# Where the softmax maxima are turned and copied in an eight-core attention and expert kernel: one row piece later, and one copy from another queue

## The chip, the cores and the metric

The kernel runs on the 8 cores of one Trainium2 chip. The metric is device time in microseconds (us) of the slowest core, from one launch to its end. A core has a matrix engine (TensorE, PE in the profile, its weight loads PEld), VectorE (DVE), ScalarE (ACT), GpSimd (POOL) and SyncE (SP, used here only to issue DMAs).

## The reference

The input is x, 4 x 1024 x 128. Four residual blocks follow each other, each with a layer norm ahead of it:

- an RWKV time mix (a scan over time) and its channel mix;
- a mixture of 8 experts with the two best of each token, 128 -> 256 -> 128;
- causal attention with 16 heads of width 8 and a relative bias that is interpolated from a 32 x 32 grid per head;
- the same mixture of experts again, with the same weights.

What matters for the change is the attention:

```python
attn = jnp.einsum('bhnd,bhmd->bhnm', q, k) * scale + rel[None]
attn = jnp.where(mask, -jnp.inf, attn)
attn = jax.nn.softmax(attn, axis=-1)      # subtracts each row's maximum
out = jnp.einsum('bhnm,bhmd->bhnd', attn, v)
```

## The kernel before

**Split.** Two cores share one batch. Each does the time mix, the channel mix and the first experts for all 1024 tokens, then attention and the second experts for its own four blocks of 128 query rows. The attention lasts from about 136 to 231 us of the profile.

**Groups.** The 16 heads are taken four at a time, the own queries in two halves (lower 256, upper 256), so there are 8 groups, `u` = 0 to 7, lower half first. "The second group" is u = 1, "the fifth group" u = 4, and so on. Each group goes through two passes:

- *Maxima pass.* TensorE makes scores with the queries as rows, in one PSUM bank at a time (a "row piece", kind `piece`, matmuls of line 1287). VectorE takes each row's maximum from the bank (lines 1369 and 1372). A lower group has 6 pieces, an upper group 14. After a group's last piece, VectorE splits the negated maxima into two bf16 parts (`dve_max_part`, lines 1423 to 1429; `part` 0, 1, 2). TensorE then transposes them into a bank (kind `max`, line 1293, "turned"), ScalarE copies the 8 x 256 result from PSUM to SBUF (line 1439), and a DMA of 4 KB writes it into rows 110 and 111 of the group's query operand `QL` (line 1245). An upper group needs a second DMA, into `QU`.
- *Score pass.* TensorE makes scores again, now transposed, with those rows included, so that the maximum is subtracted by the matmul itself (kind `scores`, line 1317, with the mask by line 1321). Each unit has two halves a and b; after b, ScalarE takes the exponential of both banks (line 1452). The product with the values follows (kind `pv`, line 1334), then `copy_out` (ScalarE, line 1468), `turn_out` (TensorE line 1345, VectorE lines 1398 and 1401).

**The order** is made by a small planner at build time (lines 998 to 1056). It writes one list of events, and each engine's stream is that list with the events of other engines left out, so each engine runs its items strictly in the list's order. Pieces are put in a few units ahead of the scores that need them. The parts of a group come behind the first and second piece after its last one; `max` comes four pieces behind its last one:

```python
turn_at = at + 2 + MAX_LATER      # MAX_LATER = 2; at is the number of the group's last piece
```

The last group has no such piece left; its `max` is put in elsewhere (`late_maxima`), by a rule of its own.

**Banks.** Pieces, `max` and some others are numbered in order, and item number n uses one of three banks by n mod 3. TensorE must wait until item n - 3 has been read: by VectorE for a piece, by ScalarE's copy for a `max`.

**Waits at the scores.** The first unit of group u waits for that group's 4 KB DMA (both DMAs for an upper group). Each unit n waits for exponential n - 2. First units are numbers 0, 3, 6, 9, 12, 19, 26 and 33 for groups 0 to 7.

**DMA queues.** All the 4 KB copies are issued by SyncE (function `sp_maxima`, lines 1241 to 1245), in a fixed order with the rest of its work: maxima 0, six copies of 128 KB of the second half's keys (line 1213), maxima 1, six copies of 64 KB of the second half's queries into `QU` (line 1224), then maxima 2 to 7. GpSimd issues six more copies of 64 KB (line 1224, into `QL`) at about the same time. The first piece of the fifth group waits for all of these queries and keys.

In the event list the places that matter are, before the change (a number after # is the bank item):

```text
u=2: piece3.3#26  max2#27  s3a  piece3.4#28  piece3.5#29  s3b
u=3: piece4.3#33  max3#34  s5a  piece4.4#35  s5b
u=4: piece5.3#50  max4#51  s10b  pv2.1  copy_out2  piece5.4#52  piece5.5#53 ... s12a
u=5: piece6.3#66  max5#67  s15b  pv4.0  turn_out3#68  piece6.4#69  s16a
u=6: piece7.3#84  max6#85  s22b  pv5.0  turn_out4#86  piece7.4#87  s23a
```

Of the kernel before, what the change touches and what calls it, by code (L numbers as in the profile page):

```python
# [100 lines left out]
def build(nc, x, w, out):  # L101
    with ExitStack() as ctx:
# [31 lines left out]
        for group, fields in PACKED.items():  # L134
# [4 lines left out]
            at = 0  # L139
# [64 lines left out]
        def tile(t, c, first=0):  # L204
            return t[:, first + c * TC:first + (c + 1) * TC]
# [10 lines left out]
        def load_packed(e, g):  # L216
            rows = S if g == "rel" else P
            dst = c_rel[0:S] if g == "rel" else cst[g][:, :]
            e.dma_start(dst, w[g][0:rows]).then_inc(s_c[g], 16)
# [779 lines left out]
        MAX_LATER = 2  # L999
# [8 lines left out]
        def make_pieces(upto):  # L1008

            while made[0] < min(upto, len(pieces)):  # L1010
                n = made[0]
                events.extend((kind, 0, arg) for kind, arg in entry.get(n, ()))
                events.append(("piece", *pieces[n]))
                made[0] += 1
                final = made[0] == len(pieces)
                for u, at in enumerate(last_piece):
                    for i in range(PARTS):
                        if n == at + 1 + i // 2 or final and at + 1 + i // 2 > n:
                            events.append(("part", u, i))
                    turn_at = at + 2 + MAX_LATER  # L1020
                    if n == turn_at:
                        events.append(("max", u, 0))
                    elif final and turn_at > n:
                        late_maxima.append(u)
# [65 lines left out]
        def sp_attention_early(e):  # L1090

            ln3.wait_normed(e, NT)
            e.wait_ge(w1_split, 2)
            e.wait_ge(w2_split, 2)
            keys = KK[REL0:REL0 + KEY_ROWS, :, :, :].rearrange("p a b n -> p (a b) n")
            e.dma_start(keys, w["key_rows"].unsqueeze(1).to_broadcast([KEY_ROWS, NH, T])).then_inc(A["key_rows"], 16)
            mask_rows(e, QL, 0, NOWN, A["mask_rows"])
            for g in range(HG - 1):
                sp_lower_bias(e, g)

        def sp_lower_bias(e, g):
            e.wait_ge(rel_done, g + 1)
            for p in range(3):
                e.dma_start(QL[rel_rows[p], g, :, :], REL3[g][0:SW * HG, p, :]).then_inc(A["rel_ld" if g else "rel0_ld"], 16)
# [39 lines left out]
        def act_keys(e, h, ps=k_first, made=(A["k_mm"], 1)):  # L1144
            e.wait_ge(*made)
            e.activation(K3[h][0], ps, ACT.Identity, bias=vec(BK)).then_inc(A["k_hi"], 1)
# [17 lines left out]
        def act_queries(e, h, ps=q_first, made=(A["q_mm"], 1)):  # L1164
            if h == 0:
                e.wait_ge(A["bqs"], 1)
            e.wait_ge(*made)
            e.activation(Q3[h][:, 0, :], ps[:, 0:HQ], ACT.Identity, bias=bqs, scale=SCALE)
            e.activation(QF[h], ps[:, 0:HQ], ACT.Identity, bias=bqs, scale=SCALE).then_inc(A["q_f32"], 1)
# [19 lines left out]
        def act_values(e, h):  # L1189

            e.wait_ge(A["prep"], 1)
            e.wait_ge(A["v_mm"], h + 1)
            for i in range(NB // HALVES):
                b = h * NB // HALVES + i
                dst = VS[:, :, b * HG * VW:(b + 1) * HG * VW].rearrange("p g (j w) -> p g j w", w=VW)[:, :, :, 0:D]
                src = PVB[:, i * P:(i + 1) * P].rearrange("p (g j d) -> p g j d", g=HG, j=HG)
                ins = e.activation(dst, src, ACT.Copy)
            ins.then_inc(A["vs"], 1)
# [4 lines left out]
        def sp_keys(e, h):  # L1203
            if h == 0:
                e.wait_ge(A["key_rows"], 16)
            for p in range(3):
                if p == 0:
                    e.wait_ge(A["k_hi"], h + 1)
                else:
                    e.wait_ge(A["k_split"], 3 * h + p + 1)  # L1210
                for r in [r for r in range(TERMS) if K_PARTS[r] == p]:
                    dst = KK[r:QK_ROWS:TERMS].rearrange("p a b n -> p (a b) n")[:, :, h * CH:(h + 1) * CH]
                    e.dma_start(dst, K3[h][p]).then_inc(A["k_ld"], 16)

        def lower_queries(h):
            return QL[:, :, :, h * HQ:(h + 1) * HQ]
# [17 lines left out]
        def sp_queries(e):  # L1234
            query_rows(e, 0, 1, lower_queries(0), A["q2_ld"])

        def sp_upper_queries(e):
            for p in range(3):
                query_rows(e, 1, p, QU, A["u_ld"])

        def sp_maxima(e, u):
            half, g = GROUPS[u]
            e.wait_ge(A["mxt"], u + 1)
            for dst in (lower_queries(half)[MAX0:ROWS, g], QU[MAX0:ROWS, g])[:1 + half]:
                e.dma_start(dst, MXT[u % 2][0:NMAX, :]).then_inc(nm_ld[u], 16)
# [187 lines left out]
        def act_attention(e, items):  # L1433
            for kind, u, arg, no in items:
                if kind == "max":
                    if u >= 2:
                        e.wait_ge(nm_ld[u - 2], 16 * (1 + GROUPS[u - 2][0]))
                    e.wait_ge(A["ready"], no + 1)
                    e.activation(MXT[u % 2][0:NMAX, :], bank[bank_of[no]].bitcast(BF16)[0:NMAX, 0:HQ], ACT.Copy)\
                        .then_inc(A["mxt"], 1)  # L1440
                elif kind == "keys":
                    act_keys(e, arg, bank[bank_of[no]], (A["ready"], no + 1))
                elif kind == "queries":
                    act_queries(e, arg, bank[bank_of[no]], (A["ready"], no + 1))
                elif kind == "values":
                    act_values(e, arg)
                elif kind == "scores" and arg[1] == 1:
                    n = arg[0]
                    e.wait_ge(A["scores"], 2 * (n + 1))
                    if n >= NPR:  # L1450
                        e.wait_ge(A["pv"], pack_no[UNITS[n - NPR][:2]] + 1)
                    e.activation(PR[n % NPR], s_ps[n % 2][:, :, :], ACT.Exp).then_inc(A["exps"], 1)  # L1452
                elif kind == "own_norm" and arg == 0:
                    ln5.act_square(e, 0)
                elif kind == "own_norm":
                    ln5.act_scale(e, 0)
                elif kind == "own_gates" and arg == 0:
                    f2.act_hi(e, 0)
                elif kind == "own_exp":
                    f2.act_gate_exp(e, 0)  # L1460
                elif kind == "copy_out":
                    half = GROUPS[u][0]
                    e.wait_ge(A["pv"], pack_no[u, len(PACKS[half]) - 1] + 1)
                    if u == 0:
                        e.wait_ge(A["own_x"], 3)
                    if u >= 2:
                        e.wait_ge(A["ready"], item_of["turn_out", u - 2, 0] + 1)
                    e.activation(OS[u % 2], PVB[:, 0:HQ], ACT.Copy).then_inc(A["os"], 1)
# [38 lines left out]
        @block.sync  # L1507
        def _(e):
            e.dma_start(tile(X, 0), tile(x, 0)).then_inc(s_x[0], 16)
            load_packed(e, "first")  # L1510
            for c in range(1, NT):
                e.dma_start(tile(X, c), tile(x, c)).then_inc(s_x[c], 16)
            load_packed(e, "tm")
            load_packed(e, "f")
            e.dma_start(w1_raw, w["W1"]).then_inc(s_w1, 16)
            load_packed(e, "cm")
            load_packed(e, "rel")
            e.dma_start(w2_raw, w["W2"]).then_inc(s_w2, 16)
            for g in ("bits", "at"):
                load_packed(e, g)  # L1520
            sp_attention_early(e)
            sp_keys(e, 0)
            sp_queries(e)
            sp_lower_bias(e, HG - 1)
            sp_upper_bias(e)
            sp_maxima(e, 0)
            sp_keys(e, 1)
            sp_maxima(e, 1)
            sp_upper_queries(e)
            for u in range(2, len(GROUPS)):  # L1530
                sp_maxima(e, u)
            for c in range(NOWN // TC):
                e.wait_ge(f2.added, f2.q0 + c + 1)
                e.dma_start(tile(out, c), tile(XO, c)).then_inc(stored, 16)
            e.wait_ge(stored, 16 * (NOWN // TC))
# [256 lines left out]
```

## Time and profile before

| what | value |
|---|---|
| median of 3 runs | 263.31 us (262.67 to 273.46) |
| the profiled execution's own time | 263.46 us |
| its span, slowest core (core 5) | 261.4 us |
| PE busy in that span | 225.9 us (86%) |
| DVE busy | 197.0 us (75%) |
| ACT busy | 168.4 us (64%) |
| POOL busy | 59.2 us (23%) |

The profile shows the slowest core of one execution. The span runs from its first to its last instruction; the device time has 2.1 us around it. Times below count from the span's start.

### The profile page before, as it was taken

To read this page: it belongs to the slowest core of one execution; us is meant where nothing else is said; L and a number is where in the kernel's file an instruction comes from. 1 tells how busy PE (TensorE), PEld (TensorE's weight loads), DVE (VectorE), ACT (ScalarE), POOL (GpSimd) and SP (SyncE) were. 2 spreads that over 40 slices of the span, in tenths; PEclk is the share of its full clock that TensorE was granted. 3 is DMA by queue.
4 is the path that set the end of the run, shared out by engine and by line. 5 is a ranking of instruction groups with operands and counts; after the bars stand their busy time and mean duration, and the time that the engine had idled before them with its cause. 6 is when DMAs were issued, how large, how long until landed. Compare 5 with 4: busy or idle time off the path is not lost.

```text
span 261.4 us, 4355 instructions; the slowest of 8 cores (258.4 to 261.4 us)
## 1 busy us (share of the span) xinstructions
PE 225.9 (86%) x1478; PEld 156.0 (60%) x1478; DVE 197.0 (75%) x490; ACT 168.4 (64%) x298; POOL 59.2 (23%) x70
## 2 busy tenths in 40 slices
PE   2799678789699999999778576999899989999895
PEld 1466355658586776767544244555354556778894
DVE  0675899863864989898897898898887734378985
ACT  3677938596476785598641445555565689687683
POOL 1013174652322001699500063000000001001000
PEclk9997958799799999999999999999999999999999
DMA  5980000000000008811451054000000000000001
GB/s 111 318 278 0 1 1 3 0 0 0 0 3 0 1 0 94 229 45 43 132 135 51 14 143 100 3 0 5 4 0 3 2 5 0 4 0 3 0 0 43
DMA packets 8938, 11.59 MB, mean 44 GB/s; under 512 B 932, under 2 KB 7108, under 8 KB 8660
## 3 DMA queue, kind: packets, MB, share of 16 engines
q1 hardware_dynamic: 8172, 10.65, 15.6%
q0 software_dynamic: 336, 0.46, 0.8%
q8 instruction: 12, 0.20, 0.3%
q10 hardware_dynamic: 408, 0.20, 0.3%
q14 instruction: 10, 0.08, 0.1%
HBM read 6.77 MB, written 0.26 MB: 27 GB/s over the span
## 4 chain that ended last, share of the span: by engine, by line
PE 54%; DVE 20%; ACT 11%; issue 8%; DMA 6%; SPq 0%; DVEq 0%; ACTq 0%
PE pair L1334 7%; PE pair L1317 6%; PE pair L1287 5%; DVE work L838 4%; PE pair L408 3%; PE pair L808 3%; PE pair L615 3%; PE pair L809 3%; PE pair L810 3%; DVE gated_lo L856 2%; PE pair L879 2%; DMA QL<-work 2%; DVE work L1369 2%; PE pair L880 2%; PE pair L886 2%
## 5 line engine op out<-in xcount | busy, mean ns | idle before, releaser
L1452 ACT ACTIVATE under_gated<-pair 128x1024 f32<-128x1024 f32 x40 | 40.3, 1023 | 19.7 <-PE pair L1317 19.5
L828 ACT ACTIVATE work<-pair,c_f 128x512 f32<-128x512 f32 (+1 forms) x64 | 33.3, 576 | 11.3 <-DVE work L838 7.3
L1369 DVE CUSTOM_DVE_ANT_0 work<-pair,c_at 128x512 bf16<-128x512 f32 (+1 forms) x64 | 32.6, 553 | 7.0 <-PE pair L1287 6.2
L838 DVE TENSOR_TENSOR work<-work,pair 128x1024 f32<-128x1024 f32 (+1 forms) x32 | 30.5, 952 | 5.1 <-PE pair L819 3.2
L808 PE MATMUL pair<-h_hi,w_hi 128*128 128x512 f32 (+1 forms) x64 | 24.1, 377 | 1.0 <-ACT work L828 1.0
L1287 PE MATMUL pair<-KK,QL 110*128 110x512 bf16 (+1 forms) x64 | 20.0, 356 | 4.0 <-DVE work L1369 2.8
L845 ACT ACTIVATE gated_hi<-work 128x1024 fp32r<-128x1024 f32 x16 | 16.9, 1059 | 9.7 <-PE pair L886 5.5
L1317 PE MATMUL pair<-QL,KK 112*128 112x256 bf16 (+1 forms) x128 | 22.0, 260 | 0.9 <-DMA QL<-work 0.9
L1334 PE MATMUL pair<-under_gated,VS 128*32 128x256 f32 (+1 forms) x384 | 22.3, 350 | 0.1
L809 PE MATMUL pair<-h_lo,w_hi 128*128 128x512 f32 (+1 forms) x64 | 21.6, 337 | 0.0
L810 PE MATMUL pair<-h_hi,w_lo 128*128 128x512 f32 (+1 forms) x64 | 21.6, 337 | 0.0
L1372 DVE TENSOR_REDUCE work<-pair 128x1 f32<-128x512 f32 x32 | 20.4, 683 | 1.4 <-PE pair L1287 1.4
L856 DVE TENSOR_TENSOR gated_lo<-work,gated_hi 128x1024 fp32r<-128x1024 f32 x16 | 21.3, 1338 | 0.1
L688 POOL TENSOR_TENSOR h_lo<-H,h_hi 128x256 fp32r<-128x256 f32 x2 | 1.9, 943 | 78.8 <-ACT h_hi L684 78.8
L408 PE MATMUL pair<-H,KK 128*128 128x256 f32 x48 | 17.1, 529 | 0.0
L408 PEld LDWEIGHTS pair<-H,KK 128*128 128x128 f32 x48 | 13.2, 280 | 4.4 <-issue 1.0
L808 PEld LDWEIGHTS pair<-h_hi,w_hi 128*128 128x128 f32 x64 | 12.1, 189 | 4.6 <-ACT work L828 1.5
L879 PE MATMUL pair<-gated_hi,w_hi 128*128 128x512 f32 x32 | 14.2, 443 | 0.7 <-ACT gated_hi L845 0.6
L1317 PEld LDWEIGHTS pair<-QL,KK 112*128 112x128 bf16 x128 | 11.5, 98 | 5.0 <-DMA QL<-work 1.1
L1334 PEld LDWEIGHTS pair<-under_gated,VS 128*32 128x32 f32 x384 | 9.8, 109 | 7.3 <-issue 3.2
L1321 PE MATMUL pair<-c_bits 128*128 128x128 bf16 x64 | 13.2, 219 | 0.0
L1287 PEld LDWEIGHTS pair<-KK,QL 110*128 110x128 bf16 x64 | 5.9, 98 | 11.9 <-DVE work L1369 6.0
(209 smaller groups left out, 532.9 us busy)
## 6 DMA issues: line engine op xcount, KB each, us to landing
QL<-in_W SPq DMA_DIRECT2D x2, 1024.0 KB, 10.1
KK<-in_key_rows SPq DMA_DIRECT2D x1, 2048.0 KB, 17.0
KK<-under_h SPq DMA_DIRECT2D x12, 128.0 KB
QL<-under_own_gated SPq DMA_DIRECT2D x12, 80.0 KB
c_at<-in_at SPq DMA_DIRECT2D x1, 641.0 KB, 13.2
c_cm<-in_cm SPq DMA_DIRECT2D x1, 640.0 KB, 9.6
X<-in_x SPq DMA_DIRECT2D x4, 128.0 KB, 4.3
QU<-under_own_gated SPq DMA_DIRECT2D x12, 40.0 KB
```

Of the source, the lines that this page charges most:

```text
L408: last = e.matmul(ps, self.WM[:, m, half, :], src, start=(half == 0), stop=(half == 1), skip_group_check=True)
L808: e.matmul(ps[:, k, :], w1_hi[:, ex, ks], h_hi[:, at], start=True, stop=False)
L809: e.matmul(ps[:, k, :], w1_hi[:, ex, ks], h_lo[:, at], start=False, stop=False)
L810: m = e.matmul(ps[:, k, :], w1_lo[:, ex, ks], h_hi[:, at], start=False, stop=True)
L828: ins = e.activation(self.room.r[s % 2][:, k, :], self.z_ps[s % 2][:, k, :], ACT.Relu, bias=at_col["b1"][:, ex * HB + k:ex * HB + k + 1])
L838: e.tensor_tensor(self.room.gated[s % 2], self.room.r[s % 2], self.g_ps.unsqueeze(1).to_broadcast([P, HB, self.width]), ALU.mult).then_inc ...
L856: e.tensor_tensor(self.room.lo[:, s % NHG], self.room.gated[s % 2], self.room.hi[:, s % NHG].bitcast(F32), ALU.subtract).then_inc(made, 1)
L1287: m = e.matmul(bk[:, c0:c0 + n], query_columns(half, g, j, k0 >= CH, slot * P, P)[0:MAX0], KK[0:MAX0, g, j, k0:k0 + n], start=True, stop=T ...
L1317: m = e.matmul(ps[:, c0:c0 + n], KK[0:ROWS, g, j, kb * P:(kb + 1) * P], query_columns(half, g, j, kb >= 4, q0, n)[0:ROWS], start=True, sto ...
L1334: m = e.matmul(PVB[32 * j:32 * j + 32, q0:q0 + n], VS[:, g, v0:v0 + 32], PR[unit_no[u, arg, i] % NPR][:, b, c0:c0 + n], start=(kb == 0), s ...
L1369: ins = e.tensor_tensor_reduce(dump[no % 2][i][:, 0:n], bk[:, c0:c0 + n], at_col["mask"][:, CH - n:], 1.0, 1e8 * NEG, ALU.add, ALU.max, dst)
L1452: e.activation(PR[n % NPR], s_ps[n % 2][:, :, :], ACT.Exp).then_inc(A["exps"], 1)
```

## The change

Two edits. The `max` of groups 2 to 6 comes one piece later in the event list (group 7 keeps its place, since it has no piece left for either rule). The second group's 4 KB DMA is issued by ScalarE right behind its own PSUM copy, and is gone from SyncE's list, where the queries' copies now follow the keys' directly.

```diff
-                    turn_at = at + 2 + MAX_LATER
+                    turn_at = at + 2 + MAX_LATER + (u >= 2)
                     if n == turn_at:
                         events.append(("max", u, 0))
...
-        def sp_maxima(e, u):
+        def copy_maxima(e, u):
             half, g = GROUPS[u]
             e.wait_ge(A["mxt"], u + 1)
             for dst in (lower_queries(half)[MAX0:ROWS, g], QU[MAX0:ROWS, g])[:1 + half]:
...
                     e.activation(MXT[u % 2][0:NMAX, :], bank[bank_of[no]].bitcast(BF16)[0:NMAX, 0:HQ], ACT.Copy)\
                         .then_inc(A["mxt"], 1)
+                    if u == 1:
+                        copy_maxima(e, u)
...
-            sp_maxima(e, 0)
+            copy_maxima(e, 0)
             sp_keys(e, 1)
-            sp_maxima(e, 1)
             sp_upper_queries(e)
             for u in range(2, len(GROUPS)):
-                sp_maxima(e, u)
+                copy_maxima(e, u)
```

By the planner's rule the list then reads at those places:

```text
u=2: piece3.3#26  s3a  piece3.4#27  max2#28  piece3.5#29  s3b
u=3: piece4.3#33  s5a  piece4.4#34  max3#35  s5b
u=4: piece5.3#50  s10b  pv2.1  copy_out2  piece5.4#51  max4#52  piece5.5#53 ... s12a
u=5: piece6.3#66  s15b  pv4.0  turn_out3#67  piece6.4#68  max5#69  s16a
u=6: piece7.3#84  s22b  pv5.0  turn_out4#85  piece7.4#86  max6#87  s23a
```

## Rows read from the trace of the kernel before

**Rows 1.** The cores: span and mean granted TensorE clock of the slowest.
```profile
core 5: 261.4 us, clock 0.967
```

**Rows 2.** Windows: length, busy us of PE, PEld, DVE, ACT, POOL; clock; DMA share; GB/s.
```profile
160.00:176.00 16.00, 14.77 (x167) 8.77 (x167) 13.60 (x48) 8.46 (x11) 0.00 (x0) 1.00 0.07 17
176.00:192.00 16.00, 14.95 (x153) 7.36 (x152) 13.91 (x38) 9.20 (x12) 0.00 (x0) 1.00 0.01 4
192.00:214.00 22.00, 20.66 (x230) 12.13 (x227) 14.91 (x52) 13.55 (x19) 0.00 (x0) 1.00 0.01 2
```

**Rows 3.** Timeline around the second group's first scores: start, length, [idle before <- releaser].
```profile
158.26 0.38 PE L1287 MATMUL pair<-KK,QL 110*128 110x512 bf16 x1
...
159.35 0.16 DVE L1429 SCALAR_TENSOR_TENSOR work<-work 128x8 bf16<-128x8 f32 x1
...
159.66 0.27 PE L1293 MATMUL pair<-c_bits,work 128*8 128x128 bf16 x2 [1.01 <-DVE work L1429]
...
160.82 0.28 PE L1317 MATMUL pair<-QL,KK 112*128 112x256 bf16 x1 [0.89 <-DMA QL<-work]
...
161.53 0.42 DVE L1369 CUSTOM_DVE_ANT_0 work<-pair,c_at 128x256 bf16<-128x256 f32 x1 [0.80 <-PE pair L1287]
```

**Rows 4.** Timeline, the second group's PSUM copy, ACT's next work, and SP's issues around it.
```profile
149.23 3.94 SPq L1213 DMA_DIRECT2D KK<-under_h  x6
...
154.88 0.37 ACT L1439 ACTIVATE work<-pair 8x256 bf16<-8x256 bf16 x1 [0.73 <-PE pair L1293]
...
155.27 1.02 ACT L1452 ACTIVATE under_gated<-pair 128x1024 f32<-128x1024 f32 x1
155.28 0.68 SPq L1245 DMA_DIRECT2D QL<-work  x1
...
156.00 3.91 SPq L1224 DMA_DIRECT2D QU<-c_cm  x6
...
157.33 2.15 ACT L1452 ACTIVATE under_gated<-pair 128x1024 f32<-128x1024 f32 x2 [1.04 <-PE pair L1317]
```

**Rows 5.** Timeline at the fourth, sixth and seventh groups' turns, VectorE and TensorE.
```profile
165.25 3.68 DVE L1372 TENSOR_REDUCE work<-pair 128x1 f32<-128x512 f32 x6 [0.24 <-PE pair L1287]
...
186.68 0.27 PE L1293 MATMUL pair<-c_bits,work 128*8 128x128 bf16 x2 [0.65 <-DVE work L1429]
...
188.69 0.21 DVE L1398 RECIPROCAL work<-pair 128x8 f32<-128x8 f32 x1 [0.95 <-PE pair L1345]
...
201.89 0.21 DVE L1398 RECIPROCAL work<-pair 128x8 f32<-128x8 f32 x1 [0.95 <-PE pair L1345]
```

**Rows 6.** The tile QL, copies issued from ScalarE: ns min/median/max of the issue.
```profile
L1224 ACTq DMA_DIRECT2D QL<-c_tm x3: 628/665/1082, 125.5 to 127.2; - x3
```

**Rows 7.** Timeline around the fifth group's turn, copy and first scores.
```profile
176.03 0.28 PE L1293 MATMUL pair<-c_bits,work 128*8 128x128 bf16 x2
...
176.40 0.37 ACT L1439 ACTIVATE work<-pair 8x256 bf16<-8x256 bf16 x1 [1.33 <-PE pair L1293]
...
176.73 1.02 ACT L1452 ACTIVATE under_gated<-pair 128x1024 f32<-128x1024 f32 x1
...
177.46 0.61 SPq L1245 DMA_DIRECT2D QU<-work  x1
177.63 2.48 DVE L1372 TENSOR_REDUCE work<-pair 128x1 f32<-128x512 f32 x4 [0.53 <-PE pair L1287]
...
177.65 0.38 ACT L1468 ACTIVATE X<-pair 128x256 f32<-128x256 f32 x1
...
179.21 0.39 PE L1317 MATMUL pair<-QL,KK 112*128 112x256 bf16 x2
```

**Rows 8.** Window in which the fifth group's second 4 KB copy moves.
```profile
178.60:179.00 0.40, 0.36 (x5) 0.03 (x1) 0.40 (x2) 0.25 (x1) 0.00 (x0) 1.00 0.04 10
```

**Rows 9.** DMA issues by source: size of each, median us from issue to landing.
```profile
QL<-c_cm POOLq DMA_DIRECT2D x6, 64.0 KB, 4.4
```

**Rows 10.** Timeline of core 0, the fifth group's first piece.
```profile
162.27 0.38 PE L1287 MATMUL pair<-KK,QL 110*128 110x512 bf16 x1 [0.24 <-DMA QU<-c_cm]
```

## The prediction

> **What bounds the kernel now.** I looked at the cores first [rows 1]: the slowest spans 261.4 us. The change touches only the attention, so I read that by stage [rows 2]. From 160 to 214 us TensorE is busy 50.38 of 54 us, at the full granted clock, and VectorE 42.42. Neither is full. They hand each other banks, and one waits where the other is late. So the question is not what the edited instructions cost, as none is added or removed, but which gaps close and which open. I then read the timeline around each of the five turns that move.
>
> The third group's turn has two gaps in a row [rows 3]. The last piece in front of it starts at 158.26. The turn waits for VectorE's split (159.35 + 0.16) and starts at 159.66, after 1.01 us of TensorE idle. Behind it the second group's first scores wait until 160.82 for the 4 KB copy, 0.89 idle. VectorE runs dry too, 0.80 us before 161.53. That copy was issued at 155.28 [rows 4], so it took 160.82 - 155.28 = 5.5 us: it stands in SyncE's queue behind six copies of 128 KB issued from 149.23.
>
> At the turns of the sixth and seventh groups (u = 5, 6) TensorE again waits for the split, 0.65 us each, and what stands behind it (a product with the values and an output turn) comes late for VectorE, which idles 0.95 us each time (188.69, 201.89) [rows 5]; the turn's row stands once, for the sixth, and the seventh's is like it.
>
> **The change part by part.** The sum is made against the profiled execution's own 263.46 us (261.4 span and 2.1 around it). The median of the runs is 263.31, 0.15 lower, and I take that off at the end.
>
> *The second group's copy on ScalarE's queue.* ScalarE's copy ends at 154.88 + 0.37 = 155.25; the wait for it and the issue follow. An issue from ScalarE took 0.63 to 1.08 us, median 0.67 [rows 6]. What is queued behind it is the exponential at 155.27 (1.02 us), which would start at 155.9 to 156.4 and end at 156.9 to 157.4. The next exponential starts only at 157.33, after 1.04 us idle for TensorE [rows 4]. So the idle time hides 0.67 fully and 1.08 but for some 0.1. I take 0; without that cover it would be 0.67 once. How late does the data land? Bounds: an idle queue takes about 1.4 us (the copy issued at 177.46 moves by 179.00, [rows 7, 8]); a third queue that shares the DMA engines with this same backlog lands 64 KB in 4.4 us [rows 9]. So it lands between 156.7 and 159.7. I take 157.5, about 2.2 us, since 4 KB is a sixteenth of 64, nearer to the small row.
>
> *SyncE's queries.* They no longer wait for the second group's maxima at 155.28, but follow the keys, whose last issue ends at 149.23 + 3.94 = 153.2. They are issued some 2.8 us earlier and share the DMA engines with the 4 KB copy, which is in the bounds above. They can remove a wait at the fifth group's first piece (0.24 us on core 0, [rows 10]). On the slowest core I count nothing for it.
>
> *The third group's turn.* With the data there at 157.5, the first scores of the second group start right behind the piece, at about 158.5 instead of 160.82. The next piece waits only for its bank, until about 159.5, when VectorE ends its split and goes on with pieces at 0.61 us each (six in 3.68, [rows 5]). The turn (0.27) waits for the bank that VectorE frees behind the first of these, at about 160.1, the last piece follows at 160.85, and the second half of the unit comes at about 161.1, where it now stands at 161.5. VectorE gets its piece at about 160.8 instead of 161.53, but is then dry until the fifth group's first piece, 0.4 earlier than now. I take 0.4 us saved; the bounds are 0 and 1.9 (both gaps).
>
> *The fourth group's turn.* Behind it VectorE takes six pieces without a gap (165.25, 3.68 us [rows 5]), so an earlier TensorE gains nothing. 0 here, bounds 0 and the 0.24 idle in front of those six.
>
> *The fifth group's turn.* Here a wait is added. In the event list the turn falls behind s10b, pv2.1 and copy_out2. On TensorE that is good: s10b moves up by the 0.28 of the transposes, and VectorE's 0.53 idle before 177.63 shrinks by about as much. But ScalarE runs in the list's order too. Its PSUM copy, now at 176.40, gets behind the exponential (176.73, 1.02 us) and copy_out (177.65, 0.38) [rows 7]. The exponential starts 0.3 earlier, at 176.43; copy_out starts 0.92 behind it, as now (177.65 - 176.73), at 177.35; the PSUM copy follows 0.38 later, at 177.73. That is 1.33 later than now. Both 4 KB DMAs shift with it: the second now goes out at 177.46 and is there at about 178.85 (1.4 us; the window it moves in ends at 179.00 [rows 8]), so then at 180.2. The scores that need it start at 179.21 now [rows 7] and would be ready at 178.95. **They wait about 1.2 us for a DMA that costs nothing today**, and start at 180.2, 1.0 later than now. VectorE, with work in hand, loses less, about 0.6. Bounds: -0.5 (landing hidden, VectorE's gap closed) and 1.0.
>
> *The turns of the sixth and seventh groups.* The turn leaves the front of the product with the values. TensorE's 0.65 and the 0.27 of the transposes no longer precede it, so VectorE's output turn comes as soon as VectorE is free: each 0.95 idle goes. Their own DMAs come later by some 1.5 us, but their first scores (units 19 and 26) stand four units behind, with three exponentials of 1.02 us at least in between, where the fifth group's stand two behind. So nothing waits. On VectorE 0.95 each; on TensorE about 0.7, since the turn still has to be done in front of the next unit. Bounds for each: 0.3 and 0.95.
>
> *Sum.* By VectorE: -0.4 + 0.6 - 0.95 - 0.95 = -1.7. By TensorE, which carries the end after 204 us: what the fifth group costs (1.0) is regained at the sixth, since VectorE, only 0.6 late, is served there 0.95 sooner: -0.2 in place of +1.0. Then -0.7 at the seventh and -0.4 from the front: -1.3. I take TensorE's, as it is the busier one there (20.66 of 22 us against 14.91, [rows 2]). Own time 263.46 - 1.3 = 262.2; against the median, **262.0 us**.
>
> **A rule of the Trainium skill, weighed.** The rows: a 4 KB copy behind SyncE's backlog took 5.5 us, while 64 KB from GpSimd's queue landed in 4.4 through the same engines [rows 4, 9]. The Trainium skill, DMA: Bandwidth & Descriptors, section "Issuing engines are not separate DMA queues", says that starting DMAs from several engines saves only the sequencer's issue time. Read so, the copy would land no earlier, which is the third rival below. The same page's "Queues, rings and completion order" has each DMA engine take turns between the queues' rings, which would let it pass. The 4.4 us row is nearer to the second.
>
> **The rivals.**
>
> *Slower: the fifth group's late landing is carried to the end.* The place is unit 12, the price 1.0 there against the 0.4 saved in front: +0.6, so 263.9. For it: the landing margin today is only 179.21 - 178.85 = 0.36 us, and the shift is 1.33. Against it: VectorE's 0.95 gaps at the sixth and seventh turns lie behind and would take it up. It decides from the point where those gaps turn out not to be on the path, because TensorE's own work bounds everything from 180 us on.
>
> *All the gaps close and none opens.* If the landing hides after all (scores held up by banks longer than I think), the sum is -0.4 - 0.28 - 0.7 - 0.7 = -2.1: 261.2. For it: the pieces ahead of unit 12 wait for VectorE. Against it: the 1.33 shift is arithmetic on ScalarE's list, larger than the margin.
>
> *The copy lands no earlier on ScalarE's queue.* The reordered scores then stop at 160.8 as now and the turn comes after them, 0.2 lost instead of 0.4 gained: -0.7, so 262.6. Against it: [rows 9].
>
> *The gains are given back.* The gaps close, but TensorE meets other waits up to the end of attention, and at most 0.2 arrives: 263.1. For it: TensorE is 93 and VectorE 79 percent busy [rows 2], and they trade waits.
>
> **How the numbers follow.** Forecast 0.45; carried landing 0.12; all gaps 0.15; no earlier landing 0.08; given back 0.20. The range 260.9 to 263.6 holds all but the slower case, with 0.3 us at either side for the spread of some tenths between executions (262.67, 263.31, 263.46). A measurement of this kernel tells about 2% from no change, that is 5.3 us. All cases lie within 2.2 us, so: faster by over 2% 0.01, within 2% 0.98, slower 0.01.
>
> **What would show it.** Right: the second group's first scores start right behind the piece, with no DMA wait; the DMA wait appears instead at unit 12, at about 1 us, with the PSUM copy behind copy_out; VectorE's 0.95 idle before line 1398 is gone at the two output turns of [rows 5]; the turns no longer wait for line 1429. Wrong: no DMA wait at unit 12, or the wait at unit 3 still there, or the end of attention moved by less than 0.5 us or more than 2.

## The result, and the profile after the change

The changed kernel takes 266.02 us (median), the kernel before 263.24 in the same session. The ratio is **1.0094, with a 95% interval of 1.0075 to 1.0113**: 0.94% of 263.24 is 2.5 us more. I had forecast 1.3 us less. The range to 263.6 doesn't hold it. The sign was wrong, though it stays within the 2% that I had called "same".
The first view is again that of the cores; it answers to [rows 1].

```profile
core: us from the first to the last instruction, mean granted TensorE clock
core 0: 260.5 us, clock 0.967
core 1: 262.1 us, clock 0.967
core 2: 261.9 us, clock 0.961
core 3: 264.4 us, clock 0.961
...
core 5: 261.6 us, clock 0.974
core 6: 262.4 us, clock 0.967
```

Core 3 is the slowest by 2.0 us, where core 5 was, at 261.4. So I read core 3, around the second group's copy. The timeline answers to [rows 3] and [rows 4].

```profile
152.85 4.65 SPq L1224 DMA_DIRECT2D QU<-c_cm  x6
...
154.20 0.27 PE L1293 MATMUL pair<-c_bits,work 128*8 128x128 bf16 x2 [0.59 <-DVE work L1429]
...
154.51 0.37 ACT L1439 ACTIVATE work<-pair 8x256 bf16<-8x256 bf16 x1 [0.73 <-PE pair L1293]
...
154.92 0.69 ACTq L1245 DMA_DIRECT2D QL<-work  x1
...
155.65 1.02 ACT L1454 ACTIVATE under_gated<-pair 128x1024 f32<-128x1024 f32 x1 [0.76 <-PE pair L1317]
...
161.59 0.28 PE L1317 MATMUL pair<-QL,KK 112*128 112x256 bf16 x1 [3.31 <-DMA QL<-work]
...
162.30 0.42 DVE L1369 CUSTOM_DVE_ANT_0 work<-pair,c_at 128x256 bf16<-128x256 f32 x1 [1.91 <-PE pair L1287]
...
163.00 1.94 PE L1334 MATMUL pair<-under_gated,VS 128*32 128x256 f32 x16
...
165.51 0.69 DVE L1372 TENSOR_REDUCE work<-pair 128x1 f32<-128x512 f32 x1 [1.52 <-PE pair L1287]
```

Two things are to be seen. The 4 KB copy goes out at 154.92, as planned, but its reader starts at 161.59, after 3.31 us of TensorE idle: 161.59 - 154.92 = 6.7 us, where the copy from SyncE took 5.5 [rows 4]. And the product with the values takes 1.94 us, where on core 5 before it took 1.07:

```profile
161.92 1.07 PE L1334 MATMUL pair<-under_gated,VS 128*32 128x256 f32 x16
```

The windows of core 3 say why: the granted clock (third value from the end) falls to 0.50, the lower of the two levels (1.2 GHz), right behind the idle time.

```profile
core 3: us, PE busy (x) PEld busy (x) DVE busy (x) ACT busy (x) POOL busy (x), PEclk, DMA share, GB/s
158.00:160.00 2.00, 0.28 (x2) 0.00 (x0) 2.00 (x7) 1.02 (x1) 0.90 (x2) 1.00 0.57 138
160.00:162.00 2.00, 0.41 (x5) 0.37 (x5) 0.39 (x2) 0.00 (x0) 0.00 (x0) 1.00 0.33 89
162.00:164.00 2.00, 2.00 (x22) 1.04 (x23) 1.56 (x8) 1.27 (x2) 0.00 (x0) 0.76 0.00 0
164.00:166.00 2.00, 2.00 (x17) 0.74 (x10) 0.49 (x1) 0.13 (x1) 0.00 (x0) 0.50 0.04 10
166.00:168.00 2.00, 2.00 (x28) 1.11 (x26) 1.33 (x5) 1.18 (x2) 0.00 (x0) 0.89 0.00 0
```

What the copy waited for stands in the packets of the DMA queues. SyncE's copies run on q1, GpSimd's on q0, ScalarE's on q10. Core 3, first from the issue of the 4 KB to 159.6, then from 159.6 to 161.0 (packets, MB, share of the 16 DMA engines):

```profile
q1 hardware_dynamic: 520, 0.31, 38.4%
q0 software_dynamic: 220, 0.30, 28.8%
...
q1 hardware_dynamic: 362, 0.18, 47.1%
q0 software_dynamic: 14, 0.02, 5.6%
q10 hardware_dynamic: 10, 0.00, 1.3%
```

For 4.7 us nothing of the 4 KB moves, while SyncE's and GpSimd's packets do; then all of it moves within 1.0 us, in eight packets of 512 bytes and two of 4. A query copy of 64 KB is 128 packets of 512 bytes on q1. Before the first packet on q10 (at 159.70), 383 of them have started on core 3, by count three copies of the six; over the cores it is 260 to 501.

TensorE waits for this copy on all eight cores, for 3.00, 2.61, 3.47, 3.31, 3.10, 2.57, 3.31 and 2.31 us. Cores 2, 3 and 6 idled longest, and on these three the clock falls; on the other five it stays at 1.00.

At the fifth group's turn the timeline answers to [rows 7]. This wait I had forecast.

```profile
179.77 0.28 PE L1293 MATMUL pair<-c_bits,work 128*8 128x128 bf16 x2
...
179.90 0.38 ACT L1470 ACTIVATE X<-pair 128x256 f32<-128x256 f32 x1
...
180.17 0.36 ACT L1439 ACTIVATE work<-pair 8x256 bf16<-8x256 bf16 x1
...
181.20 0.61 SPq L1245 DMA_DIRECT2D QU<-work  x1
...
182.96 0.39 PE L1317 MATMUL pair<-QL,KK 112*128 112x256 bf16 x2 [1.16 <-DMA QU<-work]
...
183.61 0.69 DVE L1369 CUSTOM_DVE_ANT_0 work<-pair,c_at 128x512 bf16<-128x512 f32 x1 [0.64 <-PE pair L1287]
```

ScalarE's PSUM copy (180.17) stands behind copy_out (179.90), and the scores wait 1.16 us for a DMA that cost nothing before.

**Where the time went, by stage.** In each trace I took the starts of the second group's turn (TensorE, line 1293) and of the output turns (VectorE, line 1398, eight of them), and subtracted. The third output turn has unit 12's late scores ahead of it, the fourth the sixth group's turn, the fifth the seventh group's.

```text
                     2nd turn   to 1st   1st to 3rd  3rd to 4th  4th to 5th  5th to 8th  8th to the
kernel, core         starts at  out-turn                                                 span's end
before, 5             154.57     14.82     12.20        7.10       13.20       26.43       33.04
after, 3 (clock fell) 154.20     17.75     13.25        6.08       12.59       26.83       33.66
after, 5              153.74     15.40     13.24        6.08       12.59       26.83       33.71
```

The four middle columns are the same on all eight cores of either kernel within 0.02, which makes them a fine measure. From before's slowest core to after's: -0.37 + 2.93 + 1.05 - 1.02 - 0.61 + 0.40 + 0.62 = 3.00 us, the difference of the spans. On core 5 the second term is 0.58.

That term can be split at the start of the second group's scores. From there to the first output turn it is 8.76 us on each of the five cores at full clock and 10.36 or 10.37 on the three others, so the lower clock costs a core 1.6 us. Before, core 5 had 8.57 there and 6.25 in front of it; core 3 now has 7.39 in front. The 2.93 are thus 1.14 for the later data, 1.60 for the clock and 0.19 for what else changed behind the scores, where the turn now stands.

### The profile page after: what moved, and what is told of

Its sections match the earlier page's. It is cut to its first block, busy times and chain, and to the rows that moved or that the text cites. A ratio compares the mean times of both kernels' runs of the same rounds, so it can differ in the third digit from the quotient of the medians.

```text
span 264.4 us, 4355 instructions; the slowest of 8 cores (260.5 to 264.4 us)
## 1 busy us (share of the span) xinstructions
PE 224.8 (85%) x1478; PEld 154.2 (58%) x1478; DVE 197.2 (75%) x490; ACT 168.4 (64%) x298; POOL 59.3 (22%) x70
## 4 chain that ended last, share of the span: by engine, by line
PE 51%; DVE 22%; ACT 10%; issue 8%; DMA 7%; SPq 1%; DVEq 0%; ACTq 0%
PE pair L1334 7%; PE pair L1317 5%; PE pair L1287 4%; DVE work L838 4%; PE pair L808 3%; PE pair L408 3%; PE pair L615 3%; PE pair L810 3%; PE pair L809 3%; DMA QL<-work 3%; DVE work L1372 2%; DVE gated_lo L856 2%; PE pair L879 2%; DVE work L1369 2%; PE pair L880 2%
## 5 line engine op out<-in xcount | busy, mean ns | idle before, releaser
L1287 PE MATMUL pair<-KK,QL 110*128 110x512 bf16 (+1 forms) x64 | 21.1, 364 | 4.7 <-DVE work L1369 2.8
L1334 PE MATMUL pair<-under_gated,VS 128*32 128x256 f32 (+1 forms) x384 | 23.2, 360 | 0.1
L408 PE MATMUL pair<-H,KK 128*128 128x256 f32 x48 | 14.8, 470 | 0.3 <-ACT H L318 0.3
L408 PEld LDWEIGHTS pair<-H,KK 128*128 128x128 f32 x48 | 11.4, 242 | 4.0 <-issue 1.1
```

The source lines that it names most:

```text
L408: last = e.matmul(ps, self.WM[:, m, half, :], src, start=(half == 0), stop=(half == 1), skip_group_check=True)
L1287: m = e.matmul(bk[:, c0:c0 + n], query_columns(half, g, j, k0 >= CH, slot * P, P)[0:MAX0], KK[0:MAX0, g, j, k0:k0 + n], start=True, stop=T ...
L1334: m = e.matmul(PVB[32 * j:32 * j + 32, q0:q0 + n], VS[:, g, v0:v0 + 32], PR[unit_no[u, arg, i] % NPR][:, b, c0:c0 + n], start=(kb == 0), s ...
```

## The experiments

My theory after the result: DMAs that SyncE and ScalarE issue are served in the order in which they were issued, whichever of the two issued them. Moving the maxima to ScalarE let SyncE's query copies start 2.8 us sooner, and so in front. By the issue time of six (4.65 us, 0.78 each), (154.92 - 152.85) / 0.78 = 2.7, about three of them go out ahead of the 4 KB (three on six cores, four on two). The rivals: ScalarE's queue is slow by itself, or the queues take turns, and the copy is late for another reason.

**Each half of the change alone.** The first takes the planner's line and leaves the copy on SyncE:

```diff
-                    turn_at = at + 2 + MAX_LATER
+                    turn_at = at + 2 + MAX_LATER + (u >= 2)
```

> Only the turns of groups 2 to 6 one piece later; the second group's copy stays on SyncE ahead of the queries. Theory 1 (what made the change slow is that the 4 KB copy now lands behind query copies that SyncE issued before it): the copy lands 5.4 us after its issue, as before, so unit 3 waits for it about 2 us from the piece on (161 less 158.6) and no core's clock falls; unit 12 still waits 1.2 us for its DMA; the output turns of the sixth and seventh groups gain 0.95 us each. Time within 0.3 us of before's, ratio 0.998 to 1.002. Rival (the later turns are what costs): ratio 1.006 or more, and unit 3's wait as long as in the changed kernel (2.3 us or more on every core).

Measured: ratio 1.0015 (0.9989 to 1.0041), that is no difference. On its slowest core (5) the copy is issued at 155.68 and the scores start at 160.79:

```profile
155.68 0.68 SPq L1245 DMA_DIRECT2D QL<-work  x1
...
156.40 3.91 SPq L1224 DMA_DIRECT2D QU<-c_cm  x6
...
160.79 0.28 PE L1317 MATMUL pair<-QL,KK 112*128 112x256 bf16 x1 [1.75 <-DMA QL<-work]
```

5.1 us from issue to reader, 4.7 to 5.6 over the cores; TensorE idles 1.2 to 2.2 us in one piece, and the clock stays at 1.00.

The second takes the queue's edit and leaves the planner (SyncE's list changes as in the changed kernel, not shown again):

```diff
                         .then_inc(A["mxt"], 1)
+                    if u == 1:
+                        copy_maxima(e, u)
```

> Only the second group's copy on ScalarE's queue, turns where they were. Theory 1: the copy takes 6.0 to 6.7 us instead of 5.4, so unit 3 waits 1.5 to 2.2 us behind the turn instead of 0.9; nothing is regained later; ratio 1.002 to 1.006. My prediction's assumption (lands in about 2.2 us, something else made the profile's wait): no wait at unit 3, ratio 0.996 to 0.999. Rival (the later turns cost all): ratio 1.000.

Measured: **1.0145 (1.0105 to 1.0185)**. So the queue's edit does the harm by itself. That the ratio is above the changed kernel's 1.0094, though the planner's edit alone is worth nothing, has one visible part, the clock on core 4 below. On three of the four cores that can be read the copy's reader starts 5.6 to 6.0 us behind its issue. On the fourth, core 4, it is 6.6; TensorE idles 1.33 us ahead of the turn and 1.75 behind it, the clock is at 0.50 for some 7 us (4 on the changed kernel's core 3), and the first output turn comes 18.22 us behind the second turn (14.65 to 15.05 on the other three).

**Order of issue, or the queue?** The changed kernel, but SyncE waits with its query copies until ScalarE has issued the 4 KB:

```diff
                     if u == 1:
                         copy_maxima(e, u)
+                        e.sem_inc(A["nm_issued"], 1)
...
             sp_keys(e, 1)
+            e.wait_ge(A["nm_issued"], 1)
             sp_upper_queries(e)
```

> The changed kernel, but SyncE holds the queries' copies back until ScalarE has issued the 4 KB copy. Theory 1 (copies of both queues are served in the order of issue): the 4 KB copy lands 5.0 to 5.5 us after its issue, as from SyncE, unit 3 waits about 2 us, ratio 0.998 to 1.003. Rival 2 (ScalarE's queue itself is served late next to two busy queues, whatever stands in SyncE's): it takes 6.5 us again, wait 2.6 to 3.5 us, ratio 1.008. Rival 3 (queues take turns, and the queries were the competition): it lands within 2.5 us, no wait, ratio 0.995.

Measured: 0.999 (0.9962 to 1.0018). On core 0 the copy is issued at 152.98 and read at 158.32, 5.3 us later (4.4 to 5.8 over the seven cores whose scores wait for it, mean 5.2):

```profile
152.98 0.70 ACTq L1245 DMA_DIRECT2D QL<-work  x1
...
153.75 3.89 SPq L1224 DMA_DIRECT2D QU<-c_cm  x6
...
158.32 0.28 PE L1317 MATMUL pair<-QL,KK 112*128 112x256 bf16 x1 [1.99 <-DMA QL<-work]
```

The same queue, the same bytes, another order of issue: 5.2 us, as from SyncE (mean 5.2 in the planner's edit alone), and not 6.3 (the changed kernel's mean, 5.7 to 6.8). Both rivals fall. ScalarE's queue isn't slow, as it lands in SyncE's time where the order is the same; and it doesn't take turns with SyncE's, or the 4 KB would have passed the key copies here and landed sooner than from SyncE. The packets say the same. On core 0 the last packet of the keys starts at 155.79, the 4 KB follow from 156.63 to 157.18, and only 45 query packets stand in front of them (0 to 45 over the cores, where the changed kernel has 260 to 501).

The clock fell on two cores in this profile too (4 and 6, to 0.50 for about 3 us). They have the second longest and the longest span in it, 261.2 and 262.1 us, so the clock has a share here as well.

The other way round: SyncE issues the 4 KB itself, behind all six query copies (shown against the kernel before).

```diff
             sp_keys(e, 1)
-            sp_maxima(e, 1)
             sp_upper_queries(e)
-            for u in range(2, len(GROUPS)):
+            for u in range(1, len(GROUPS)):
```

(with the later turns)

> The changed kernel, but the second group's copy is SyncE's again, behind all six query copies. It is issued at about 157.5 and its data stand behind all the queries', so unit 3 waits until about 162 to 162.5. Theory 1: the changed kernel is a milder form of this, with three or four of six query copies ahead; here unit 3 waits 3.5 to 4 us, the clock falls on all cores, ratio 1.012 to 1.016. Rival 2 (ScalarE's queue is what is slow): lands no later than in the changed kernel, ratio 1.009 or less.

Measured: **1.0163 (1.0119 to 1.0207)**. TensorE waits 3.7 to 4.5 us on every core, and on every core the clock falls and the product with the values takes 1.93 or 1.94. The late data and the clock are the changed kernel's fault, here without ScalarE's queue. The lateness has another make-up, though: SyncE issues the copy only 2.9 to 4.5 us behind the second turn (0.7 in the changed kernel), since it issues six query copies first, and from issue to reader it takes 4.0 to 5.0.

**The clock's share.** In the changed kernel 20 products of 256 columns, which nobody reads, stand ahead of the wait, in the bank that the scores then overwrite:

```diff
+                    if b == 0 and u == 1 and no_unit == first_unit[u]:
+                        for _ in range(20):
+                            e.matmul(ps[:, 0:256], KK[0:MAX0, g, 0, 0:P], query_columns(half, g, 0, False, 0, 256)[0:MAX0],
+                                     start=True, stop=True, skip_group_check=True)
+                    if b == 0 and no_unit == first_unit[u]:
+                        e.wait_ge(nm_ld[u], 16 * (1 + half))
```

> The changed kernel with 20 products of 256 columns put in front of the wait for the second group's 4 KB copy, into the bank that the scores behind the wait overwrite. They leave nothing out and their results are never read; they only keep TensorE busy for about 2 us of the idle time. Theory (the fall of the granted clock to 0.5 behind this idle time is what sets cores 2, 3 and 6 of the changed kernel 2.4 us behind the others): the idle time that is left is about 1.3 us or less on every core, the clock stays at 1.00 from 162 to 168 us, the product with the values behind it takes 1.07 us for 16, not 1.94, and the eighth output turn stands 74.1 us behind the second group's turn on all cores, so the kernel takes about 1.7 us less than the changed one: 264.3, ratio to before 1.004. Rival (the late data itself is the cost, and the clock falls for another reason): the clock falls on some cores all the same, and the ratio stays at 1.009. Rival (the added products delay the scores): the data are there and the scores start later than they would, ratio above 1.009.

Measured: 1.0044 (1.0025 to 1.0063), half of the loss back by adding work. On core 0:

```profile
157.87 2.35 PE L1315 MATMUL pair<-QL,KK 110*128 110x256 bf16 x20
160.96 0.28 PE L1321 MATMUL pair<-QL,KK 112*128 112x256 bf16 x1 [0.75 <-DMA QL<-work]
...
162.37 1.07 PE L1338 MATMUL pair<-under_gated,VS 128*32 128x256 f32 x16
```

The idle time left is 1.1 us or less on every core, the clock is 1.00 on all eight, and the first output turn comes 15.0 to 16.1 us behind the second turn on all, where cores 2, 3 and 6 needed 17.8 to 17.9. From the scores to the first output turn it is 8.8 us, as on the changed kernel's cores at full clock (10.4 on the struck ones). So the fall of the clock costs a core 1.6 us; the rest of what these cores are behind the others (17.8 to 17.9 against 15.2 to 15.9) is data that came later there. It costs the kernel, whose time is that of the slowest core, 1.0094 - 1.0044 = 0.5%, 1.3 us (each ratio is against the kernel before in its own session; their intervals don't overlap).

**The fifth group alone.**

```diff
-                    turn_at = at + 2 + MAX_LATER
+                    turn_at = at + 2 + MAX_LATER + (u == 4)
```

> The kernel before with only the fifth group's maxima turned one row piece later. Theory (the predicted late landing is real by itself): the first scores of the fifth group wait 1.1 to 1.2 us for the copy, the third, fourth and fifth output turns show the fifth 1.0 us later than before, and of this 0.4 to 1.0 is left at the eighth: 73.7 + 0.4 to 1.0 us behind the second group's turn, ratio 1.002 to 1.004. Rival (the wait is taken up by VectorE's idle time of 0.95 us at the sixth and seventh turns): the eighth output turn at 73.7 as before, ratio 1.000 within 0.001.

Measured: 1.0017 (0.9997 to 1.0037). By itself the ratio hardly tells it from 1. The stages do: the third output turn comes 13.24 us behind the first, not 12.20, on all eight cores, and everything behind keeps before's distances (7.10, 13.21, 26.42). The wait stands in the list of TensorE's waits from 150 to 230 us (us in total, times, longest), here of core 7:

```profile
PE pair L1293 <- DVE work L1429: 3.6, 5, 1.0
PE pair L1287 <- DVE work L1369: 1.7, 5, 0.7
PE pair L1162 <- DVEq L1380: 1.6, 1, 1.6
PE pair L1317 <- DMA QU<-work: 1.2, 1, 1.2
```

All of the 1.04 is carried to the end.

**The sixth and seventh alone**, run on two chips:

```diff
-                    turn_at = at + 2 + MAX_LATER
+                    turn_at = at + 2 + MAX_LATER + (u in (5, 6))
```

> The kernel before with only the turns of the sixth and seventh groups (u = 5, 6) one piece later. Theory 1: no DMA wait appears anywhere, each 0.95 us idle of VectorE at the output turn goes; TensorE's share reaches the end in part: 1.0 to 1.6 us, ratio 0.994 to 0.997. Rival (what is gained there is given back before the end of attention, because TensorE's own work bounds from 204 us on): ratio 0.999 to 1.001.

> The kernel before with the maxima of the sixth and seventh groups alone turned one row piece later, as once before on a disturbed chip (ratio 0.995). Theory (the two 0.95 us idle times of VectorE go and no wait comes): the eighth output turn 72.3 us behind the second group's turn, 1.4 us sooner than before, ratio 0.995 (0.993 to 0.997). Rival (the gain is given back before the end): ratio 0.999 to 1.001.

Measured: 0.9951 (0.9907 to 0.9996), and again **0.9937 (0.9915 to 0.9959)**, 261.57 us against 263.42. It beats the kernel before by 0.6%, and the changed one by about 1.6% if ratios of two sessions may be divided (1.0094 / 0.9937 = 1.0158). VectorE at the sixth group's turn, core 0 of the second run:

```profile
184.43 0.16 DVE L1429 SCALAR_TENSOR_TENSOR work<-work 128x8 bf16<-128x8 f32 x1
184.51 1.28 DVE L1372 TENSOR_REDUCE work<-pair 128x1 f32<-128x512 f32 x2
185.72 0.21 DVE L1398 RECIPROCAL work<-pair 128x8 f32<-128x8 f32 x1
185.96 0.23 DVE L1401 TENSOR_TENSOR under_h<-pair,work 128x64 f32<-128x64 f32 x1
```

The 0.95 us idle ahead of line 1398 [rows 5] is gone. The stages are 6.08, 12.59 and 26.85 against 7.10, 13.20 and 26.43: -1.02, -0.61 and +0.42, together 1.2 us, the same as in the changed kernel. The ratio says 1.7 us, with 1.1 to 2.2 in its interval, so the stages agree with it at its lower end.

**The maxima between the keys.** If the order of issue rules, the 4 KB should go before the backlog. In this kernel SyncE issues three of the six key copies, then the second group's maxima, then the rest:

```diff
-            sp_keys(e, 1)
+            sp_keys(e, 1, (0,))
             sp_maxima(e, 1)
+            sp_keys(e, 1, (1, 2))
             sp_upper_queries(e)
```

(`sp_keys` gets a third argument, the parts that it copies; part 0 is three copies.)

> The kernel before with the second group's 4 KB copy on SyncE after the first three of the six key copies instead of after all six. Theory 1 (copies are served in the order of issue): only three key copies stand before it, so it lands about 3 us after its issue and no wait is left at unit 3 on any core; the turn's wait of 1.0 us for VectorE stays; the keys and queries come some 2 us later, needed at the fifth group's first piece, which may wait up to 1 us more. Ratio 0.996 to 1.001. Rival 2 (the landing is slow because the DMA engines are busy with anything): lands after 5 us as now, wait unchanged.

> The copy between the keys as in the run beside it, and the turns of the third, sixth and seventh groups one piece later, those of the fourth and fifth where they were. Theory 1: no wait at unit 3 of over 0.5 us, none at unit 12, the idle of VectorE gone at both output turns: 1.5 to 2.5 us faster, ratio 0.990 to 0.994. Rival (given back later): 0.997 or more.

> The copy between the keys, and all the turns later as in the changed kernel. It differs from the run beside it only at the fourth and fifth groups. If the fifth group's late landing is regained at the sixth (as my sum had it for VectorE), it is within 0.5 us of that run; if it is carried, it is 0.6 to 1.0 us slower. In either case it must be well below the changed kernel, ratio 0.991 to 0.997, if the second group's late copy is what made that one slow.

Measured for the first, with the turns as before: 1.003 (0.9991 to 1.0068). On core 3:

```profile
154.37 0.68 SPq L1245 DMA_DIRECT2D QL<-work  x1
155.09 1.94 SPq L1213 DMA_DIRECT2D KK<-under_h  x3
157.07 3.90 SPq L1224 DMA_DIRECT2D QU<-c_cm  x6
...
163.05 0.38 PE L1287 MATMUL pair<-KK,QL 110*128 110x512 bf16 x1 [1.47 <-DMA QU<-c_cm]
```

The 4 KB now pass three key copies. On core 3, q1 has eight packets of 512 bytes from 156.26 to 156.51, 2.1 us behind the issue at the most and in the midst of the keys' packets of 1024 bytes, which go on to 159.43. The second group's scores no longer wait for a DMA, but the queries go out later and the fifth group's first piece waits 1.3 to 1.9 us for them (up to 0.5 before). The first output turn comes at 15.5 to 15.6, 0.7 to 0.8 later than on before's core 5. A wait was traded for another. The two variants with later turns (third, sixth and seventh; or all) have no ratio, so what was expected of their times is neither borne out nor refuted by one. Their stages add up as the others do: from the first output turn to the third 12.20 without the fifth group's shift and 13.24 with it, then 6.08, 12.59 and 26.83 in both; the first output turn comes at 15.4 to 15.9. The second of them is 1.04 behind the first in the stages: the fifth group's late landing is carried. By the stages neither reaches the 1.5 to 2.5 us that I expected of the first: 1.2 gained behind the first output turn stand against 0.6 to 1.0 lost in front of it. The later turn of the third group, with its scores in front, thus gains nothing there either.

The stages of all kernels, side by side (us, columns as above; the range over the readable cores where they differ by more than 0.05):

```text
                          to 1st        1st to  3rd to  4th to  5th to   8th to
kernel                    out-turn      3rd     4th     5th     8th      the end
before                    13.5 to 15.0  12.20    7.10   13.21   26.43   33.0 to 33.3
after, clock at 1.00      15.2 to 15.9  13.24    6.08   12.59   26.83   33.4 to 33.7
after, clock fell         17.8 to 17.9  13.24    6.08   12.59   26.84   33.4 to 33.7
planner's edit alone      14.6 to 15.0  13.24    6.08   12.59   26.83   33.0 to 33.1
queue's edit alone        14.7 to 18.2  12.20    7.10   13.21   26.43   33.5 to 33.7
4 KB issued first         14.0 to 16.8  13.24    6.08   12.59   26.83   33.0 to 33.3
4 KB behind the queries   18.1 to 19.6  13.24    6.08   12.59   26.84   33.0 to 33.3
work in the wait          15.0 to 16.1  13.32    6.08   12.59   26.83   33.4 to 33.8
fifth alone               13.7 to 15.0  13.24    7.10   13.21   26.42   33.1 to 33.3
sixth and seventh alone   14.2 to 14.9  12.20    6.08   12.59   26.83   33.0 to 33.3
between the keys          15.5 to 15.6  12.20    7.10   13.21   26.43   33.0 to 33.1
```

## Why the prediction was wrong

- **The step that failed first is "I take 157.5, about 2.2 us".** The landing, which I put at about 2.2 us from the issue, took 5.7 to 6.8 us, outside my bounds of 1.4 to 4.4. Both bounds came from rows that don't bear on it: one copy with nothing ahead of it, and copies that GpSimd issued, whose packets (q0) run between SyncE's as ScalarE's (q10) don't. The nearest row was the one of the copy itself, 5.5 us behind SyncE's backlog, and I let it stand only as the price to be saved. The rival with no earlier landing had the right mechanism, and I gave it 0.08. It too was short, as it still forecast a gain of 0.7: I wrote that SyncE's queries "share the DMA engines with the 4 KB copy, which is in the bounds above", and didn't see that, issued 2.8 us sooner, about three of them would be ahead of it. Holding them back brings 6.3 to 5.2. The Trainium skill, DMA: Bandwidth & Descriptors, "Issuing engines are not separate DMA queues", says that another engine saves only issue time; the runs agree, as the copy came no earlier from ScalarE (5.2 us with the same copies ahead, as from SyncE). The turns between rings that the same page of the Trainium skill states under "Queues, rings and completion order", and which I had preferred, didn't bring it forward: no run shows the small copy passing what SyncE had issued.
- **The third group's turn, forecast -0.4.** With the copy on SyncE (planner's edit alone) the stage is about as before (14.70 on its slowest core, 14.82 on before's): the 1.01 us wait of the turn goes, and the wait for the copy grows from 0.89 to 1.75. With the copy on ScalarE it is +0.3 to +1.1 against before's core 5 on the cores at full clock, in one idle time of 2.3 to 3.1 us, and +2.9 on core 3, of which 1.6 is the clock. That idle time would bring the clock down stands in no term of my sum and in no rival: I took [rows 2]'s full clock for granted under the change.
- **The fourth group's turn, 0, and the exponential behind ScalarE's issue, 0.** Nothing in the runs speaks against either; neither was measured by itself. The exponential starts at 155.65, hidden by a TensorE that waits until 161.59.
- **The fifth group, unit 12 late by 1.0.** Right in place, cause and size: the order on ScalarE is as written, the wait 1.16, the shift 1.04.
- **"Regained at the sixth".** Wrong. The sum had -0.2 in place of +1.0, and then -0.7 for the seventh, -0.9 in all. The runs show +1.04 and -1.23, independent of each other: one alone and the other alone add up to what both do together. VectorE's idle times at the sixth and seventh turns are worth the same whether unit 12 came late or not. My rival "carried to the end", given 0.12, had that landing right, but not its reason: it let TensorE bound everything from 180 us on, so that the gaps at the sixth and seventh turns would be worth nothing, and they were worth 1.2.
- **The sixth and seventh.** The two idle times of 0.95 are gone; worth 1.02 and 0.61, less 0.40 given back behind the fifth output turn: 1.2, within the bounds (0.6 to 1.9).
- **Not foreseen: the end.** The last output store takes about 0.6 us longer in the changed kernel: 2.76 us from VectorE's last add to the span's end on core 3, 2.17 on core 5 before. It is so in all three kernels that copy from ScalarE's queue with no added wait (2.5 to 2.9 us), and in none of the others, nor in the one where SyncE waits for ScalarE's issue (2.1 to 2.4). The traces show what goes with it. In those three kernels, on every core, one 8 KB packet of the kind "instruction" runs on queue q14, 0.8 to 1.1 us behind the last add, in the midst of the store. Elsewhere none runs between the last add and the end. The queues of core 3 from 261.0 to 264.4:

```profile
q1 hardware_dynamic: 288, 0.26, 22.6%
q14 instruction: 1, 0.01, 1.1%
```

In these three SyncE's list is one copy and its wait shorter. That this moves the packet into the store, and that the packet makes it slower, is a reading; no experiment tests it.

The upper end of the range, 263.6, stands 0.5 above the highest case that it holds (263.1), not 0.3; the measured time is beyond either.

Together: by terms the forecast was -1.3; on the slowest core the terms measured are +2.9 (second group's copy: 1.1 later data, 1.6 the clock, 0.2 the rest), +1.0, -1.2 and +0.6, less a 0.4 earlier start: 3.0 in the profiled execution, 2.5 by the ratio.

## What to carry to other kernels

A small copy that is urgent isn't made so by another engine's queue; look at what has been issued ahead of it on either, and count what the move lets go sooner on the queue that it leaves. When an order of events is shifted by one rule for all groups, work out each place by itself and take only those where nothing late is read soon: two of the five places here gave 1.2 us, one cost 1.0, and the rule for all hid this. Idle time of TensorE can cost more than itself: where the clock fell behind it, a core lost another 1.6 us, so the wait and the clock behind it are two terms.

## What was not expected of the hardware

- The granted clock fell from 1.00 to 0.50 behind idle times of 3.31 and 3.47 us, and not behind 2.57, 2.61, 3.00 or 3.10 in the same kernel; with SyncE held back it fell on two cores that had idled 2.46 and 2.48 and not on one with 2.37; with the queue's edit alone, on one that had idled 1.33 and, 0.3 later, 1.75; with the copy behind all queries, on all cores (3.7 to 4.5). So idle time right before isn't all that decides. The price is 16 products in 1.94 us instead of 1.07, and 10.4 us instead of 8.8 from the scores to the next output turn.
- A 4 KB copy from ScalarE's queue took 5.2 us (mean) with SyncE's query copies issued behind it, 6.3 with about three issued in front. In the changed kernel its packets began only behind 260 to 501 of SyncE's query packets, while GpSimd's ran between SyncE's. What serves the two engines' DMAs in order of issue isn't shown, only that the order of issue, not the engine, changes the landing.
- 20 unused products made the kernel 0.5% faster than without them.
